# A decoder layer on eight cores: negated minima instead of maxima, the sink as a column, and rotary products read from PSUM

### What does this kernel compute?

```python
q = _apply_rope(q...); k = _apply_rope(k...)
# rope: concatenate([x1*cos + x2*sin, -x1*sin + x2*cos]); half of the frequencies are 0
attn = jnp.einsum('bqhmd,bkhd->bhmqk', q, k) * sm_scale
mask = (q_pos >= k_pos) & (q_pos < k_pos + SW)
attn = jnp.where(mask, -jnp.inf, attn)
sink = jnp.broadcast_to(s[:, :, :, None, None], attn.shape[:-1] + (1,))
w = jax.nn.softmax(jnp.concatenate([attn, sink], axis=-1), axis=-1)[..., :-1]
out = jnp.einsum('bhmqk,bkhd->bqhmd', w, v).reshape(B, L, NQ * HD)
x = x + _L0_attn_ref(_layernorm(x), ...)
x = x + _L0_xattn_ref(_layernorm(x), ctx_512, ...)
x = x + _L0_ffn_ref(_layernorm(x), ...)
```

### Which lines change?

The rotary products on VectorE read the projection's PSUM bank, and apply the norm's scale themselves, instead of reading ScalarE's copy; ScalarE copies only the half that isn't rotated. A projection's bank is then free when its products are made. Projections are made one unit later (`self_inputs`). The step on the scores negates them and keeps the minimum, which is the negated maximum; the instructions that negated maxima are gone. The exponential takes scale -1. The probabilities have rows of 130: the negated sink stands in the last column, put there once by GpSimd, and is the start of the minimum and the 129th column of the exponential, so that the row sum holds it; its own subtraction, exponential and addition are gone.

```diff
-    return [(own("q3", "v"), own("q2"), own("q1")),
-            (next_("k", "q0"), own("q3"), own("q2")),
-            (next_("q1"), next_("k", "q0"), own("q3")),
-            (next_("q2"), next_("q1"), next_("k", "q0"))][u]
+    return [(own("q2"), own("q2"), own("q1")),
+            (own("q3", "v"), own("q3"), own("q2")),
+            (next_("k", "q0"), next_("k", "q0"), own("q3")),
+            (next_("q1"), next_("q1"), next_("k", "q0"))][u]
...
-BANKS = [("proj", 0, s) for s in range(4)]
+BANKS = [("proj", 0, s) for s in range(3)]
...
-        probs = [sb(f"probs{i}", [P, 8, P]) for i in range(4)]
+        rows = [sb(f"probs{i}", [P, 8, P + 2]) for i in range(4)]
+        probs = [r[:, :, 0:P] for r in rows]
...
             kind, which = BANKS[i][0], BANKS[i][-1]
-            if kind == "proj":
-                pe.wait_ge(proj_out, NPROJ * BANKS[i][1] + which + 1)
+            if kind == "proj" and PROJ[which] == "v":
+                pe.wait_ge(v_out, BANKS[i][1] + 1)
+            elif kind == "proj":
+                pe.wait_ge(rot_done, NROPE * BANKS[i][1] + which + 1)
...
             def rotate(b, what):
-                src = roped[ROPE_BUF[what]][:].rearrange("p h (t a) d -> p h t a d", a=2)[:, :, :, 0, :]
-                dve.wait_ge(proj_out, b * NPROJ + seq + 1)
+                src = proj_bank("proj", b, seq)[:].rearrange("p (h t a d) -> p h t a d", t=2, a=2, d=16)[:, :, :, 0, :]
+                dve.wait_ge(plain_out, i + 1)
...
-                nc.vector.tensor_tensor(rot_a[i % 2][:], src, rope_sb[:, 0][:, None].to_broadcast([P, 8, 2, 16]),
-                                        ALU.mult)
-                nc.vector.tensor_tensor(rot_b[i % 2][:], src, rope_sb[:, 1][:, None].to_broadcast([P, 8, 2, 16]),
-                                        ALU.mult).then_inc(rot_done, 1)
+                for x in range(2):
+                    last = nc.vector.scalar_tensor_tensor(
+                        out=rot[i % 2][:, x], in0=src, scalar=proj_scale(b, what),
+                        in1=rope_sb[:, x][:, None].to_broadcast([P, 8, 2, 16]), op0=ALU.mult, op1=ALU.mult)
+                last.then_inc(rot_done, 1)
...
                         last = nc.vector.tensor_tensor_reduce(
-                            out=probs[buf][:, h, :], in0=score_ps[half][:, i * P:(i + 1) * P],
-                            in1=(mask_sb if masked else no_mask)[:], scale=1.0, scalar=start,
-                            op0=ALU.add, op1=ALU.max, accum_out=peak[:, buf, h:h + 1])
+                            out=rows[buf][:, h, 1:P + 1], in0=score_ps[half][:, i * P:(i + 1) * P],
+                            in1=(mask_sb if masked else no_mask)[:],
+                            scale=-1.0 if masked or scaled_here(1, b) else ln_also[1][:, b:b + 1],
+                            scalar=rows[buf][:, h, P + 1:P + 2] if masked else -MASKED,
+                            op0=ALU.add, op1=ALU.min, accum_out=neg_peak[:, buf, h:h + 1])
...
-                    dve.wait_ge(peaked, 2 * n + half + 1)
...
-                    last = nc.vector.tensor_scalar(neg_peak[:, buf, cols], peak[:, buf, cols],
-                                                   ln_also[1][:, b:b + 1] if behind else -1.0, None, ALU.mult)
-                    if masked:
-                        last = nc.vector.tensor_tensor(
-                            sink_arg[:, buf, cols], sink_sb[:, 8 * u + 4 * half:8 * u + 4 * half + 4],
-                            peak[:, buf, cols], ALU.subtract)
-                    last.then_inc(shift_ready, 1)
...
-                    nc.vector.tensor_tensor(denom[:, buf, :], row_sum[:, buf, :], sink_exp[:, buf, :],
-                                            ALU.add).then_inc(summed, 1)
-                    dve.wait_ge(summed, n + 1)
...
-                nc.scalar.activation(roped[ROPE_BUF[what]][:].rearrange("p a b c -> p (a b c)"), ps[:],
-                                     ACT.Copy, scale=scale).then_inc(proj_out, 1)
+                dst = roped[ROPE_BUF[what]][:].rearrange("p h (t a) d -> p h t a d", a=2)[:, :, :, 1, :]
+                src = ps[:].rearrange("p (h t a d) -> p h t a d", t=2, a=2, d=16)[:, :, :, 1, :]
+                nc.scalar.activation(dst, src, ACT.Copy, scale=scale).then_inc(plain_out, 1)
...
-                        if n < SELF:
-                            nc.scalar.activation(sink_exp[:, buf, :], sink_arg[:, buf, :], ACT.Exp)
-                    last = nc.scalar.activation(probs[buf][:, h, :], probs[buf][:, h, :], ACT.Exp,
...
+                    last = nc.scalar.activation(rows[buf][:, h, 0:count], rows[buf][:, h, 1:1 + count], ACT.Exp,
+                                                bias=neg_peak[:, buf, h:h + 1], scale=-1.0,
                                                 accum_out=row_sum[:, buf, h:h + 1])
...
+            def place_sinks(u):
...
+                nc.gpsimd.tensor_scalar(rows[u][:, :, P + 1], sink_sb[:, 8 * u:8 * u + 8], -1.0, None,
+                                        ALU.mult).then_inc(sink_ready, 1)
```

More of the change, by code:

```diff
@@ L173, in decoder_layer @@
         fold_b = [over("fold_b0", [P, 512], F32, "xn", 0), over("fold_b1", [P, 512], F32, "roped1", 0)]
-        rot_a = [sb(f"rot_a{i}", [P, 8, 2, 16]) for i in range(2)]
-        rot_b = [sb(f"rot_b{i}", [P, 8, 2, 16]) for i in range(2)]
-        probs = [sb(f"probs{i}", [P, 8, P]) for i in range(4)]
+        rot = [sb(f"rot{i}", [P, 2, 8, 2, 16]) for i in range(2)]
+        rows = [sb(f"probs{i}", [P, 8, P + 2]) for i in range(4)]
+        probs = [r[:, :, 0:P] for r in rows]
         gate_keeper = sb("gate_keeper", [P, 8])
         table_keeper = sb("table_keeper", [P, 1])
-        peak, neg_peak, sink_arg, sink_exp, row_sum, denom, inv_sum = [
-            sb(name, [P, 4, 8]) for name in
-            ("peak", "neg_peak", "sink_arg", "sink_exp", "row_sum", "denom", "inv_sum")]
+        neg_peak, row_sum, inv_sum = [sb(name, [P, 4, 8]) for name in ("neg_peak", "row_sum", "inv_sum")]
         probs_t = [sb(f"probs_t{j}", [P, 512]) for j in range(2)]
         head_out = [[sb(f"head_out{i}_{x}", [P, 4, P], F32R) for x in ("hi", "lo")] for i in range(2)]
-        flat_probs = [p[:].rearrange("p a b -> p (a b)") for p in probs]
+        flat_probs = [r[:].rearrange("p a b -> p (a b)")[:, 0:1024] for r in rows]
         gate_t = [flat_probs[i][:, 0:512] for i in range(2)]
@@ L218, in decoder_layer @@
         xn_ready, ln_turned, xn_t_hi, xn_t_ready = sem("xn_ready"), sem("ln_turned"), sem("xn_t_hi"), sem("xn_t_ready")
-        projected, proj_out = sem("projected"), sem("proj_out")
-        rot_done, roped_done, qk_turned = sem("rot_done"), sem("roped_done"), sem("qk_turned")
+        projected, v_out = sem("projected"), sem("v_out")
+        plain_out, rot_done, roped_done, qk_turned = sem("plain_out"), sem("rot_done"), sem("roped_done"), sem("qk_turned")
         k_hi, q_hi, k_ready, q_ready = sem("k_hi"), sem("q_hi"), sem("k_ready"), sem("q_ready")
         zeroed = sem("zeroed")
-        scored, peaked, shift_ready, exped = sem("scored"), sem("peaked"), sem("shift_ready"), sem("exped")
-        summed, inv_ready, normed, last_normed = [sem(x) for x in ("summed", "inv_ready", "normed", "last_normed")]
+        sink_ready = sem("sink_ready")
+        scored, peaked, exped = sem("scored"), sem("peaked"), sem("exped")
+        inv_ready, normed, last_normed = [sem(x) for x in ("inv_ready", "normed", "last_normed")]
         p_turned, p_t0_ready, p_t1_ready = sem("p_turned"), sem("p_t0_ready"), sem("p_t1_ready")
@@ L322, in latent_query_bank, with proj_scale @@
             return score_ps[0] if i == CU else proj_bank("cq", i)
+        def proj_scale(b, what):
+            return ln_also[0][:, b:b + 1] if what[0] == "q" else ln_rs[0][:, b, 0:1]
         def norm_bank(k):
@@ L699, in _ @@
             turn_qk(0, "q0")
-            project(0, "q2")
             for n in range(10):
@@ L939, in peaks @@
                     dve.wait_ge(*split_lo(NPROJ - n))
+                b = batch_of(n)
+                if masked:
+                    dve.wait_ge(sink_ready, buf + 1)
+                elif not scaled_here(1, b):
+                    dve.wait_ge(scale_ready, b + 2)
                 for half in range(2):
@@ L944, in peaks @@
                         h = 4 * half + i
-                        start = sink_sb[:, 8 * u + h:8 * u + h + 1] if masked else MASKED
                         last = nc.vector.tensor_tensor_reduce(
-                            out=probs[buf][:, h, :], in0=score_ps[half][:, i * P:(i + 1) * P],
-                            in1=(mask_sb if masked else no_mask)[:], scale=1.0, scalar=start,
-                            op0=ALU.add, op1=ALU.max, accum_out=peak[:, buf, h:h + 1])
+                            out=rows[buf][:, h, 1:P + 1], in0=score_ps[half][:, i * P:(i + 1) * P],
[3 more added lines that the diff above has]
+                            op0=ALU.add, op1=ALU.min, accum_out=neg_peak[:, buf, h:h + 1])
                         if i == 3:
@@ L953, in peaks @@
```

(47 more changed lines are left out.)

### What did one profiled run look like?

How to read it: one execution, slowest core, us unless ns; L and a number is a source line. 1 busy time by engine, 2 the same in 40 slices (tenths; PEclk the granted TensorE clock), 3 DMA queues, 4 the chain that set the end, 5 groups by cost and what they waited for, 6 DMA issues and landing times.

```text
span 166.1 us, 2957 instructions; the slowest of 8 cores (161.4 to 166.1 us)
## 1 busy us (share of the span) xinstructions
PE 136.7 (82%) x906; PEld 105.4 (63%) x906; DVE 128.7 (78%) x486; ACT 106.7 (64%) x317; POOL 68.9 (41%) x63
## 2 busy tenths in 40 slices
PE   0067579787987699999796799989999589999993
PEld 0044357766865667767475777647879256989883
DVE  0568689498999899799999985686667994569862
ACT  3063875959596969597785669885949932253720
POOL 8014316256654474876354436355091610033000
PEclk9999999999999999999999999999999965999999
DMA  5899999955994426130201103000000000000001
GB/s 111 166 302 303 227 204 277 236 138 184 367 329 158 168 87 208 48 126 2 108 19 55 75 2 120 10 0 2 0 6 0 2 0 0 0 0 4 0 24 39
DMA packets 5551, 17.05 MB, mean 103 GB/s; under 512 B 1472, under 2 KB 2368, under 8 KB 5056
## 3 DMA queue, kind: packets, MB, share of 16 engines
q1 hardware_dynamic: 5536, 16.87, 35.5%
HBM read 16.61 MB, written 0.26 MB: 102 GB/s over the span
## 4 chain that ended last, share of the span: by engine, by line
PE 41%; DVE 33%; ACT 8%; DMA 7%; issue 5%; SPq 4%; DVEq 0%; ACTq 0%
DMA probs<-in_wqkv 7%; DVE probs L946 7%; DVE neg_peak L960 6%; PE turn_ps L415 6%; PE pv_ps L526 4%; ACT probs L1260 4%; PE y_ps L428 3%; PE y_ps L430 3%; DVE rot_a L901 2%; PE y_ps L438 2%; PE proj_ps L561 2%; PE score_ps L419 2%; DVE k_bd_lo L879 2%; PE proj_ps L428 2%; SPq L368 2%
## 5 line engine op out<-in xcount | busy, mean ns | idle before, releaser
L1260 ACT ACTIVATE probs<-probs,neg_peak 128x128 f32<-128x128 f32 x80 | 31.0, 391 | 7.0 <-DVE sink_arg L963 6.7
L1446 POOL TENSOR_TENSOR probs<-probs,inv_sum 128x1024 f32<-128x1024 f32 (+2 forms) x14 | 22.8, 1627 | 26.6 <-DVE inv_sum L977 26.6
L1464 POOL TENSOR_TENSOR big_w_lo<-stage,big_w_hi 128x1024 fp32r<-128x1024 f32 x7 | 16.6, 2373 | 22.1 <-ACT big_w_hi L1198 22.1
L415 PEld LDWEIGHTS turn_ps<-ident_sb,probs 128*128 128x128 f32 x112 | 13.0, 147 | 11.7 <-issue 7.3
L415 PE MATMUL turn_ps<-ident_sb,probs 128*128 128x128 f32 x112 | 17.5, 290 | 2.6 <-POOL probs L1446 1.3
L946 DVE CUSTOM_DVE_ANT_0 probs<-score_ps,mask_sb,sink_sb 128x128 f32<-128x128 f32 x64 | 18.6, 344 | 0.4 <-issue 0.4
L419 PE MATMUL score_ps<-k_bd_hi,q_t_hi 128*128 128x256 f32 x48 | 14.5, 302 | 3.3 <-DVE q_t_lo L879 3.3
L1455 POOL TENSOR_TENSOR roped<-rot_a,rot_b 128x128 f32<-128x128 f32 x20 | 9.1, 475 | 16.1 <-DVE rot_b L903 16.1
L1260 ACT ACTIVATION_READ_ACCUMULATOR probs<-probs,neg_peak 128x1 f32 x80 | 15.1, 189 | 0.0
L960 DVE TENSOR_SCALAR neg_peak<-peak 128x4 f32<-128x4 f32 x20 | 14.5, 726 | 0.7
L1198 ACT ACTIVATE big_w_hi<-stage 128x1024 fp32r<-128x1024 f32 x9 | 9.5, 1053 | 7.1 <-DMA stage<-in_wqkv 7.1
(11 more groups left out here) (177 smaller groups left out, 392.4 us busy)
## 6 DMA issues: line engine op xcount, KB each, us to landing
stage<-in_experts SPq DMA_DIRECT2D x6, 512.0 KB, 4.5
stage<-in_wout SPq DMA_DIRECT2D x4, 512.0 KB, 18.0
wq_sb<-in_wq SPq DMA_DIRECT2D x2, 1024.0 KB, 6.7
wo_sb<-in_wo_t SPq DMA_DIRECT2D x1, 2048.0 KB, 11.5
stage<-in_wqkv SPq DMA_DIRECT2D x3, 512.0 KB, 8.4
probs<-in_wqkv SPq DMA_DIRECT2D x3, 512.0 KB, 12.1
wkcq_sb<-in_wkcq_t SPq DMA_DIRECT2D x2, 768.0 KB, 20.4
wqr_sb<-in_wqr_t SPq DMA_DIRECT2D x1, 768.0 KB, 16.6
```

The lines of the kernel that those rows point to most:

```text
L415: return nc.tensor.transpose(dst, src, ident_sb[:])
L1260: last = nc.scalar.activation(probs[buf][:, h, :], probs[buf][:, h, :], ACT.Exp, bias=neg_peak[:, buf, h:h + 1], scale=1.0 if n < SELF or ...
L1446: nc.gpsimd.tensor_tensor(probs[n % 4][:, heads, :], probs[n % 4][:, heads, :], inv_sum[:, n % 4, heads][:, :, None].to_broadcast([P, coun ...
L1464: nc.gpsimd.tensor_tensor(lo, landing(k)[0], hi.bitcast(F32), ALU.subtract)\
```

### How long did it take before?

| what | before |
|---|---|
| time, median of 3 runs | 170.42 us (169.9 to 173.98) |
| profiled execution: span of its slowest core | 166.1 us (cores 161.4 to 166.1) |
| the times of the runs / that span | 170.42 / 166.1 us |
| busy in the span: TensorE, VectorE, ScalarE, GpSimd | 136.7, 128.7, 106.7, 68.9 us |
| chain that ended last, by engine | TensorE 41%, VectorE 33%, ScalarE 8%, DMA 7% |
| chain, largest lines of VectorE | scores with maxima L946 6.5%, negation L960 6.2%, first rotary product L901 2.5% |

### What was predicted before the run?

The prediction took TensorE, busy 73.9 of 83 us between 25 and 108 us, as the bound once VectorE fell to roughly 50. It summed 170.4 - 5 - 1.5 = 163.9 us, range 159.5 to 168.5.

### Faster or slower?

Slower: a run takes 2.6% more time than it did.

The changed kernel took 174.07 us (median of 6 runs, 173.2 to 182.91) against 170.10 us (median of 6): 1.026 times the time before, 95% interval 1.019 to 1.034. Forecast were 163.9 us, 159.5 to 168.5.

The account below looks back on a forecast made before the run.

Parts of the forecast that it names:

- 5 us up to 108 us of the span: Between 25 and 108 us: of TensorE's 9 us of idle time, about 5 us were expected back.
- 1.5 behind: Behind 108 us: dropping the last two units' negations, about 1 us each on the chain, gives 1 to 2 us.
- a gain of some 6 us of VectorE's time: Rotary products on VectorE, 25 to 108 us: from PSUM at about 0.4 us each, they save some 6 of 11.9 us.
- The negation, from SBUF to SBUF, waited for GpSimd: VectorE, 25 to 108 us: SBUF-only operations seem to wait for GpSimd; removing 19 negations saves 14.3 us of VectorE's time.
- roughly 50 were forecast: VectorE between 25 and 108 us: busy time falls from 73.3 to roughly 50 us and stops bounding.
- The named way to slower: Projection banks freed by rotary products: TensorE stands about 1.4 us longer in eight units, 11 against 6.5, 175 us; slower 0.06.
- The reciprocals, feared to inherit the wait on GpSimd: Reciprocals on VectorE, still SBUF alone, might inherit the wait on GpSimd; a smaller gain, no size given.

### Why was the prediction wrong?

**The main cause.** The change makes projections one unit later, and the queue of loads waits for a projection of the second sequence before it fetches the weights of cross-attention and router. So 3.5 MB of loads and, behind them, the router's small tables left 7 to 10 us later on core 5 (the last, `tri`, at 50.8 instead of 42.4 us). VectorE came to the router's weights first and stood 3.5 to 7.0 us on the eight cores, TensorE with it; on core 5 that unit took 16.6 us. With nothing but the three small loads moved ahead of the wait, the kernel took 167.04 instead of 174.07 us, and that unit 9.5. The counter-test agrees: with only the negated minimum and the sink column the kernel took 164.36 us, and 168.45 when the same loads were put off there by one projection, with no projection moved.

**Where the prediction failed.** Its sum had two terms, both gains: 5 us up to 108 us of the span and 1.5 behind. It put at nothing, without a reason, what else waits for the projections that the change makes later. The diff moves entries of a list; the wait that this moves stands in code that the diff doesn't show. The trace of the kernel before does show it: on core 5 the load queue stood 15.0 us for a projection. The missing term measured 7.0 us.

**A second missing term.** The rotary part (products from PSUM, projections one unit later) was booked as a gain of some 6 us of VectorE's time. VectorE did get it (478 ns a product, no stretching), but with the small loads moved ahead the whole change still took 167.04 us, and without the rotary part 164.36: beside the late loads the rotary part costs 2.7 us. On core 5 two causes show, and no run separates them. Units 1 to 6 have eight projections instead of six and 3.5 us more of TensorE's work, in a stretch where TensorE is the busiest engine; and TensorE waits 1.5 us for banks that rotary products free. Together they come to 5.0 of the 5.4 us that these units take longer there; why the kernel's time shows only half of that stays open.

**What was right.** The negation, from SBUF to SBUF, waited for GpSimd; the Trainium skill, "SBUF — State Buffer", section "Who interferes with whom", says that the two share a port pair that one holds for its whole instruction, and the trace agrees (a negation of 4 numbers takes 0.17 us in the median on core 5, up to 1.96 us). Of the 160 negations with a constant scale on the eight cores, 72 took 0.54 to 1.96 us, every one beside an operation of GpSimd; the other 88 took 0.17. The score part alone, which drops the negations and the sink's own subtraction, exponential and addition, was worth 5.8 us (164.36 against 170.2 us in the runs beside it), by itself close to the 6.5 us forecast for the whole change. VectorE's busy time between 25 and 108 us came to 50.3 us where roughly 50 were forecast; that this is so close is in part luck, as it holds a wait of 7.0 us: with the small loads moved ahead it is 56.8.

**The named way to slower.** It was to be banks freed by the rotation: 1.4 us in each of eight units, 175 us in all. The time came close, by another mechanism. The one named is there, but small: on core 5 TensorE waited for rotary products twice, 0.8 and 0.7 us, and not in each unit. The reciprocals, feared to inherit the wait on GpSimd, stayed at 194 ns.

**The account.** 170.2 us, less 5.8 for the score part, plus 2.7 for the rotary part beside its late loads, plus 7.0 for the late loads, gives the 174.07 measured. It has to: each term is the difference of two runs that follow each other, so the sum confirms nothing. The parts don't simply add in every combination: the rotary part alone, with VectorE still negating, took 182.15 us, and 177.21 with the small loads ahead.

### What carries over to other kernels?

Before moving work in time, list every wait on the semaphore it raises, those of the load queue first: a buffer laid over another turns an order of computing into an order of loading. A small load that someone waits for doesn't belong behind megabytes with a condition in front of them, nor its use in the middle of a critical engine's list long before it is needed (moving the use instead of the loads wasn't run). And a change in several parts is best timed part by part: here one part gave 3.5% and another took more than it all back.

### What did the runs show of the hardware?

A wait costs more than its length. On core 5, 5.4 us of standing were followed by products at the lower of TensorE's clock levels, 1.2 instead of 2.4 GHz (mean granted clock 0.51 from 67.1 to 73.5 us), and 2.6 of the 7.1 us lost in that unit came from there. The Trainium skill, "TensorE: Matmul & The Clock Gate", section "What's actually happening", says that a gate sets the clock by how busy the engine has been; the rows agree.

Not every operation of VectorE within SBUF waits for GpSimd. The kernel before can't show it for the reciprocals: their 203 to 205 ns in self-attention on core 5 look steady, but GpSimd stood idle at each of them on all eight cores. In the changed kernel some fall into GpSimd's splits of weights, and 11 on the eight cores lie wholly inside one; they took 191 to 197 ns. On core 5 (VectorE's timeline, then GpSimd's):

```profile
106.84 0.19 DVE L973 RECIPROCAL inv_sum<-row_sum 128x8 f32<-128x8 f32 x1
...
105.18 2.36 POOL L1457 TENSOR_TENSOR big_w_lo<-stage,big_w_hi 128x1024 fp32r<-128x1024 f32 x1 [4.90 <-ACT big_w_hi L1194]
```

The section of "SBUF — State Buffer" in the Trainium skill named above lets an operation with at most one input in SBUF pass, outside the forms that use two ports; the rows agree. With two inputs in SBUF an operation does wait: with the router's three small loads moved ahead of the wait, the subtraction for the router's low half, 16 numbers per row, took 2.29 us on core 5 and ended with GpSimd's split of a weight.
